# A vision block with routed experts: prefix counts by group totals and a 0/1 matrix, and a slot table built turned

**Trace summary.** One profiled execution on the slowest core, in us unless ns is written; L12 is line 12 of the kernel. 1 busy time (PEld: TensorE's weight loads), 2 busy tenths in 40 slices (PEclk: granted clock), 3 DMA queues, 4 the chain that ended last, 5 costly groups with the idle time before them and its releaser, 6 DMA issues.

```text
span 589.3 us, 13626 instructions
## 1 busy us (share of the span) xinstructions
PE 517.0 (88%) x4830; PEld 473.2 (80%) x4830; DVE 432.8 (73%) x1039; ACT 263.7 (45%) x439; POOL 218.7 (37%) x209
## 2 busy tenths in 40 slices
PE   2989687999999999999999485678999999999982
PEld 2989587898988988988988361448999999999982
DVE  7879967687786786786786767636776787787753
ACT  1223434354453443543543127308477477476550
POOL 0346520201102102012012015048778768776564
PEclk9989988999999999999999578879999999999997
DMA  8798626211201201202102048115647647547250
GB/s 204 177 210 226 175 73 146 48 36 19 53 23 30 53 16 38 53 6 48 44 9 53 2 122 225 42 35 165 135 98 173 137 84 172 120 92 159 25 170 32
DMA packets 61896, 54.93 MB, mean 93 GB/s; under 512 B 29090, under 2 KB 52450, under 8 KB 61068
## 3 DMA queue, kind: packets, MB, share of 16 engines
q1 hardware_dynamic: 52716, 45.99, 31.0%
q0 software_dynamic: 9152, 8.59, 8.7%
HBM read 39.28 MB, written 18.27 MB: 98 GB/s over the span
## 4 chain that ended last, share of the span: by engine, by line
PE 41%; DVE 21%; issue 9%; ACT 9%; SPq 5%; DMA 5%; DVEq 4%; POOL 3%; POOLq 1%; ACTq 0%
PE PS L1032 8%; PE PS L754 7%; PE PS L737 5%; DVE wide L1408 4%; DVEq L1286 4%; PE PS L1030 4%; PE PS L728 4%; ACT hTh L1227 3%; PE PS L745 3%; PE PS L747 2%; PE PS L746 2%; DVE hTl L1739 2%; DVE wide L1435 2%; DVE wide L1442 2%; PE PS L712 2%
## 5 line engine op out<-in xcount | busy, mean ns | idle before, releaser
L1814 POOL TENSOR_TENSOR rs<-ve,nhalf 111x1 f32<-111x1 f32 (+2 forms) x40 | 26.1, 654 | 229.7 <-DVE ve L1377 160.7
L1948 POOL DMA_INDIRECT running_sums<-ye,gid x42 | 72.4, 1724 | 32.7 <-DVE ye L1763 23.5
L1032 PE MATMUL PS<-w2hl,hTh 128*128 128x384 f32 (+1 forms) x288 | 82.7, 357 | 0.0
L1030 PE MATMUL PS<-w2hl,hTl 128*128 128x192 f32 (+1 forms) x288 | 73.5, 255 | 3.7 <-DVE hTl L1739 3.7
L1922 POOL DMA_INDIRECT xe<-routed_rows,gid x48 | 53.2, 1108 | 41.1 <-DVE gid L1704 26.9
L1030 PEld LDWEIGHTS PS<-w2hl,hTl 128*128 128x128 f32 (+1 forms) x288 | 53.7, 186 | 6.0 <-issue 5.1
L1007 PE MATMUL PS<-xeT,w1h 128*128 128x370 f32 x252 | 56.0, 330 | 0.0
L712 PE MATMUL PS<-xT,wh 128*128 128x222 f32 x264 | 46.9, 287 | 7.4 <-DVE xT L1391 7.4
L1032 PEld LDWEIGHTS PS<-w2hl,hTh 128*128 128x128 f32 (+1 forms) x288 | 52.9, 184 | 0.5
L1739 DVE TENSOR_TENSOR hTl<-hf,hTh 128x740 fp32r<-128x740 f32 x42 | 39.0, 928 | 18.6 <-ACT hTh L1227 17.6
L712 PEld LDWEIGHTS PS<-xT,wh 128*128 128x128 f32 x264 | 37.8, 198 | 9.6 <-issue 9.5
(11 more groups left out here) (248 smaller groups left out, 1281.2 us busy)
## 6 DMA issues: line engine op xcount, KB each, us to landing
wide<-x SPq DMA_DIRECT2D x24, 288.0 KB, 9.6
w1r<-L_ffn_W SPq DMA_DIRECT2D x16, 384.0 KB, 5.0
rel_scores<-wide SPq DMA_DIRECT2D x66, 73.0 KB
w2r<-L_ffn_W SPq DMA_DIRECT2D x8, 576.0 KB, 4.5
w1r<-L_ffn_W SPq DMA_DIRECT2D x16, 192.0 KB, 4.5
wide<-rel_scores SPq DMA_DIRECT2D x22, 111.0 KB, 2.3
out<-running_sums SPq DMA_DIRECT2D x1, 1776.0 KB, 7.7
h_tokens<-narrow SPq DMA_DIRECT2D x24, 72.0 KB, 2.8
```

What stands on the lines that cost most here:

```text
L1030: pe.matmul(PS[0:n, bank, 0:D], hTl[:, c, at], w2hl[:, c, 0, :], start=(c == 0), stop=False, skip_group_check=True)
L1032: last = pe.matmul(PS[0:n, bank, 0:2 * D], hTh[:, c, at], both(w2hl[:, c, :, :]), start=False, stop=(c == HC - 1), skip_group_check=True)
L1948: p_.indirect_dma_start(sums, at, ye[0:r, e % 2, n, :], None, bounds_check=B * T + NT * 128 - 1, oob_is_err=True, compute_op=ALU.add).then ...
```

**Old kernel.**

| what | value |
|---|---|
| median of 3 runs | 590.6 us (589.79 to 593.19) |
| the profiled execution: time, span | 591.15 us, 589.3 us |
| TensorE matmul busy | 517.0 us, 88% |
| VectorE busy | 432.8 us, 73% |
| ScalarE busy | 263.7 us, 45% |
| GpSimd busy | 218.7 us, 37% |
| mean granted TensorE clock | 0.948 of full speed |
| chain that ended last | PE 41%, DVE 21%, issue 9%, ACT 9% |

**Task.**

```python
logits = xf @ Wg
topv, topi = jax.lax.top_k(logits, K)          # K = 2, E = 8 experts
w = jax.nn.softmax(topv, axis=-1)
order = jnp.argsort(-w[:, 0])                  # best first choice goes first
e_ids = topi[order].reshape(T * K)
w_ord = w[order].reshape(T * K)
tok_rep = jnp.repeat(order, K)
oh = jax.nn.one_hot(e_ids, E, dtype=jnp.int32)
pos = (jnp.cumsum(oh, axis=0) * oh).sum(-1) - 1
keep = pos < cap                               # cap = 740
slot = jnp.where(keep, e_ids * cap + pos, E * cap)
buf = jnp.zeros((E * cap + 1, C)).at[slot].set(xf[tok_rep])
...
h = gelu(jnp.einsum('ecd,edh->ech', buf_e, W1) + b1[:, None, :])
out = jnp.einsum('ech,ehd->ecd', h, W2) + b2[:, None, :]
y = jnp.zeros((T, C)).at[tok_rep].add(y_assign)
```

**Patch.** Two parts of the routing are computed in another way. The count of kept tokens in earlier groups is now made from the totals of each group (three one-column matmuls, copied to SBUF by VectorE) and a constant 0/1 matrix `earlier` (three matmuls of 352 columns into the bank that holds the triangular product). The matrix is built by VectorE between the first two attention steps. The slot table is built with the destinations as stationary operand, 48 columns padded to 64, and the one-hot rows as moving operand; odd and even matmuls write two halves of the partitions. VectorE copies the result out, and one float32 matmul with `folded` adds the halves and turns the table. Besides, `ohv` is computed in another order of its axes, `valid` is written after `gid`, and 26 filler matmuls stand where there were 20.

```diff
+TB = -(-NG * 2 * E // 128)      # 3
+DP = 64
@@ TensorE
             pe.matmul(PS[0:G, 7, 0:NG * width], upperb[:, :], ab[...], start=True, stop=False, ...)
-            for g in range(NG):
-                one = ab[:, g:g + 1, :, :].rearrange("p a c e -> p a (c e)")
-                last = pe.matmul(PS[0:G, 7, (g + 1) * width:(NG + 1) * width].rearrange("p (a c) -> p a c", c=width),
-                                 onesb[:, :], bc(one, [G, NG - g, width]), start=False, stop=True,
-                                 skip_group_check=True)
+            for b_ in range(TB):
+                n = min(128, NG * width - 128 * b_)
+                last = pe.matmul(PS[0:n, 2, b_:b_ + 1], ab2[:, 128 * b_:128 * b_ + n], onesb[:, :],
+                                 start=(b_ == 0), stop=True, skip_group_check=True)
+            last.then_inc(s_tot, 1)
+            pe.wait_ge(s_totb, 1)
+            for b_ in range(TB):
+                n = min(128, NG * width - 128 * b_)
+                last = pe.matmul(PS[0:G, 7, 0:NG * width], bc(totals[0:n, b_:b_ + 1], [n, G]),
+                                 earlier[0:n, b_, :, :].rearrange("p g c -> p (g c)"),
+                                 start=False, stop=(b_ == TB - 1), skip_group_check=True)
             last.then_inc(s_pre, 1)
-            keep_warm(20, 1)
+            keep_warm(26, 1)
+            pe.wait_ge(s_pad, 1)
             for j in range(2 * NG):
                 pe.wait_ge(s_hot, 2 + j // NG)
-                last = pe.matmul(PS[:, 0, 0:E * NT], onehot[:, :, j], dest[:, :, :, j].rearrange("p e n -> p (e n)"),
-                                 start=(j == 0), stop=(j == 2 * NG - 1))
-            last.then_inc(s_tab, 1)
+                q0 = DP * (j % 2)
+                last = pe.matmul(PS[q0:q0 + DP, 0, 0:128], dest_all[:, :, j], onehot[:, :, j],
+                                 start=(j < 2), stop=(j >= 2 * NG - 2), skip_group_check=True)
+            last.then_inc(s_tabt, 1)
+            pe.wait_ge(s_tabc, 1)
+            pe.matmul(PS[:, 5, 0:E * NT], tableT[:, :], folded[:, :], start=True, stop=True,
+                      skip_group_check=True).then_inc(s_tab, 1)
@@ VectorE, at the start
+            v.memset(col_same[:, 0, :], 0.0)
+            dve.drain()
+            v.tensor_scalar(col_same[:, 0, E:2 * E], col_class[:, 0, 0:E], part_of[:, 1:2], None, ALU.is_equal)
+            v.tensor_scalar(col_same[:, 1, :], col_class[:, 0, :], part_of[:, 1:2], None, ALU.is_equal)
@@ VectorE, between step(0) and step(1) of attention
             v.tensor_copy(upperb[:, :], upper[:, :])
+            v.tensor_tensor(folded[:, :], ident[:, 0:E * NT], ident[:, DP:DP + E * NT], ALU.add)
+            for b_ in range(TB):
+                ch(v.tensor_scalar(earlier[:, b_, :, :],
+                                   bc(col_group[:, :].rearrange("p (g a) -> p g a", a=1), [128, NG, 2 * E]),
+                                   part_of[:, 0:1], float(8 * b_), ALU.subtract, ALU.is_gt))
+                ch(v.tensor_tensor(earlier[:, b_, :, :], earlier[:, b_, :, :],
+                                   bc(col_same[:, 1:2, :], [128, NG, 2 * E]), ALU.mult))
+                v.tensor_tensor(earlier[:, b_, :, :], earlier[:, b_, :, :],
+                                bc(col_same[:, 0:1, :], [128, NG, 2 * E]), ALU.add)
@@ VectorE, after step(1)
+            v.memset(dest_all[:, E * NT:DP, :], 0.0).then_inc(s_pad, 1)
@@ VectorE, routing
+            dve.wait_ge(s_tot, 1)
+            v.tensor_copy(totals[:, :], PS[:, 2, 0:TB]).then_inc(s_totb, 1)
             dve.wait_ge(s_pre, 1)
-            v.tensor_scalar(na[:, :], pre[:, NG, 0, :], -FAR, None, ALU.add)
-            ch(v.scalar_tensor_tensor(posx[:, :, :], pre[:, 0:NG, 0, :], -FAR, ab[:, :, 0, :], ALU.add, ALU.mult))
-            ch(v.tensor_tensor(posy[:, :, :], pre[:, 0:NG, 1, :], bc(na...), ALU.add))
-            ch(v.tensor_tensor(posy[:, :, :], posy[:, :, :], ab[:, :, 1, :], ALU.mult))
-            ch(v.tensor_tensor(pos[:, :, :], posx[:, :, :], posy[:, :, :], ALU.add))
+            ch(v.scalar_tensor_tensor(placed[:, :, :, :], pre, -FAR, ab[:, :, :, :], ALU.add, ALU.mult))
+            ch(v.tensor_tensor(pos[:, :, :], placed[:, :, 0, :], placed[:, :, 1, :], ALU.add))
...
-            ch(v.tensor_tensor(ohv[:, :, :].rearrange("p n (k g) -> p k g n", k=2), ...))
+            ch(v.tensor_tensor(ohv[:, :, :].rearrange("p n (k g) -> p n k g", k=2), ...))
...
+            dve.wait_ge(s_tabt, 1)
+            v.tensor_copy(tableT[:, :], PS[:, 0, 0:128]).then_inc(s_tabc, 1)
             dve.wait_ge(s_tab, 1)
-            v.tensor_scalar(valid[...], tab, 0.0, None, ALU.not_equal)      # moved behind gid
...
             v.tensor_tensor(gid[...], tid[:, :], tvoid[:, :], ALU.add).then_inc(s_gid, 1)
+            v.tensor_scalar(valid[...], tab, 0.0, None, ALU.not_equal)
```

More of the change, by code:

```diff
@@ L204, in build @@
         ab = piece(G, NG * 2 * E, BF16).rearrange("p (a b c) -> p a b c", a=NG, b=2)
-        na = piece(G, E)
-        posx = piece(G, NG * E).rearrange("p (a b) -> p a b", a=NG)
-        posy = piece(G, NG * E).rearrange("p (a b) -> p a b", a=NG)
+        placed = piece(G, NG * 2 * E).rearrange("p (a c b) -> p a c b", a=NG, c=2)
         pos = piece(G, NG * E).rearrange("p (a b) -> p a b", a=NG)
@@ L274, in build @@
         upperb = early("upperb", [G, G], BF16)
-        onesb = early("onesb", [G, G], BF16)
+        onesb = early("onesb", [G, 1], BF16)
+        col_group = early("col_group", [128, NG])
+        col_class = early("col_class", [128, 2, 2 * E])
+        col_same = early("col_same", [128, 2, 2 * E])
+        earlier = early("earlier", [128, TB, NG, 2 * E], BF16)
+        totals = early("totals", [128, TB], BF16)
+        folded = early("folded", [128, E * NT])
+        tableT = early("tableT", [128, 128])
         narrow_stage = ExitStack()
@@ L299, in build @@
         tvoid = piece(128, E * NT)
-        dest = piece(G, 2 * NG * E * NT, FP16).rearrange("p (e n j) -> p e n j", e=E, n=NT)
+        dest_all = piece(G, 2 * NG * DP, FP16).rearrange("p (s j) -> p s j", s=DP)
+        dest = dest_all[:, 0:E * NT, :].rearrange("p (e n) j -> p e n j", e=E)
         narrow_stage.close()
@@ L413, in build @@
         s_ab = sem("kept_classes_ready")
+        s_tot = sem("kept_totals_psum")
+        s_totb = sem("kept_totals_ready")
         s_pre = sem("kept_before_psum")
+        s_tabt = sem("turned_table_psum")
+        s_tabc = sem("turned_table_copied")
+        s_pad = sem("table_padding_ready")
         s_ohe = sem("choices_by_expert_ready")
@@ L934, in _ @@
                       start=True, stop=False, skip_group_check=True)
-            for g in range(NG):
-                one = ab[:, g:g + 1, :, :].rearrange("p a c e -> p a (c e)")
-                last = pe.matmul(PS[0:G, 7, (g + 1) * width:(NG + 1) * width].rearrange("p (a c) -> p a c", c=width),
-                                 onesb[:, :], bc(one, [G, NG - g, width]), start=False, stop=True,
-                                 skip_group_check=True)
+            ab2 = ab[:, :, :, :].rearrange("p g c e -> p (g c e)")
+            for b_ in range(TB):
[9 more added lines that the diff above has]
+                                 start=False, stop=(b_ == TB - 1), skip_group_check=True)
             last.then_inc(s_pre, 1)
-            keep_warm(20, 1)
+            keep_warm(26, 1)
+            pe.wait_ge(s_pad, 1)
             for j in range(2 * NG):
                 pe.wait_ge(s_hot, 2 + j // NG)
-                last = pe.matmul(PS[:, 0, 0:E * NT], onehot[:, :, j], dest[:, :, :, j].rearrange("p e n -> p (e n)"),
-                                 start=(j == 0), stop=(j == 2 * NG - 1))
-            last.then_inc(s_tab, 1)
+                q0 = DP * (j % 2)
[5 more added lines that the diff above has]
+                      skip_group_check=True).then_inc(s_tab, 1)
             def first_rows(half):
@@ L1625, in _ @@
             v.tensor_copy(upperb[:, :], upper[:, :])
+            v.tensor_tensor(folded[:, :], ident[:, 0:E * NT], ident[:, DP:DP + E * NT], ALU.add)
+            for b_ in range(TB):
+                ch(v.tensor_scalar(earlier[:, b_, :, :],
+                                   bc(col_group[:, :].rearrange("p (g a) -> p g a", a=1), [128, NG, 2 * E]),
+                                   part_of[:, 0:1], float(8 * b_),
+                                   ALU.subtract, ALU.is_gt))
+                ch(v.tensor_tensor(earlier[:, b_, :, :], earlier[:, b_, :, :],
+                                   bc(col_same[:, 1:2, :], [128, NG, 2 * E]), ALU.mult))
+                v.tensor_tensor(earlier[:, b_, :, :], earlier[:, b_, :, :],
+                                bc(col_same[:, 0:1, :], [128, NG, 2 * E]), ALU.add)
             ch(v.tensor_scalar(tokp[:, :], tok[:, :], float(FOLD), None, ALU.is_ge))
@@ L1664, in _ @@
             v.tensor_tensor(ab[:, :, 1, :], mp[:, :, :], t3, ALU.is_equal).then_inc(s_ab, 1)
+            dve.wait_ge(s_tot, 1)
```

(27 more changed lines are left out.)

**After the run.** Change in run time: +1.2%.

| | before | with the change |
|---|---|---|
| median, lowest to highest | 591.39 us (589.79 to 593.19) | 598.66 us (597.78 to 598.93) |
| ratio, 95% interval | | 1.0119 (1.0085 to 1.0153) |
| span of the profiled execution | 589.3 us | 595.9 us |
| mean granted TensorE clock | 0.948 | 0.946 |
| VectorE busy | 432.8 us | 436.6 us |

The account below looks back on a forecast made before the run. Both touched stretches were taken to lie on the chain that sets the end: 4.5 us saved in the routing against 5.0 us added by VectorE in attention, net plus 0.5 us, 591.0 us, range 588.5 to 593.8.

Parts of the forecast that it names:

- The gain in the routing: Routing, on the chain with nothing else running: a shorter wait for the slot table, 4.5 us saved in all.
- the cheaper prefix count: Routing: 22 prefix matmuls of 2.63 us become six matmuls and a tiny copy, about 1.4 us; 1.2 us saved.
- the positions: Routing: one operation of 352 elements and one of 176 replace the five that make the position; 0.7 us saved.
- the strided product `ohv`: Routing: the 264-element product takes 1.33 us writing with a stride, in order 0.45 expected; 0.9 us saved.
- Copying and turning the slot table: Routing, after the slot matmuls: the copy and float32 turn add 0.75 us.
- The 44 slot matmuls: Routing: from 5.19 us at clock 0.50 to about 3.0 at full clock, bounded by the second one-hot; 2.2 saved.
- The loss in attention: Between attention steps 0 and 1: nine VectorE operations of about 0.5 us and six drains add 5.0 us, none hidden.
- two terms behind it: Behind the building in attention: the prediction lists no clock loss or later loss beyond the 5.0 us added.
- The way to slower that was named: Slot matmuls still take 5.2 us, only 2.3 saved against 5.0 added: 593.5 us or a little more; slower overall 0.17.
- its two reasons: Slot matmuls: they stay at the lower clock, or two 64-column tiles gain nothing; either way still 5.2 us.

**Why the prediction was wrong.**

- **The gain in the routing was the step that failed: 4.5 us forecast, 0.06 measured.** The terms of the cheaper prefix count (1.2 us forecast, 1.15 measured), of the positions (0.7 and 0.73) and of the strided product `ohv` (0.9 and 0.71) were about right in size. Copying and turning the slot table cost 1.04 us instead of 0.75. The 44 slot matmuls were forecast to be done 3.0 us after the first one-hot, and took 6.8 us; that one term is 3.8 us, most of what the routing missed.

- **Why that term failed.** The prediction read the old pace, 0.118 us a matmul at granted clock 0.50, as one that the clock had set, and halved it. With the old form put back in the changed kernel, where filler matmuls keep the clock up, 44 slot matmuls took 5.17 us, from full clock down to half of it at an unchanged pace, against 5.19 us before at half of it. The clock was not the limit. In the new form the limit was the stride of the streamed (moving) operand: its neighbouring elements lie 88 bytes apart. With 128 of them a matmul took 0.298 us in one tile and 0.152 in two; with the elements side by side the same two tiles took 0.073 us, even at the lower clock. The old form streams only 48 elements at this stride, which at 2.3 ns each (0.298 us over 128) would come to 0.112 us, an estimate, of its 0.118. So the swap of the two operands, meant as a gain, put 128 strided elements where 48 had been streamed. For the old form this is argued and not shown, as its 128 weights lie 88 bytes apart too and nothing separated the two.

- The Trainium skill, SBUF — State Buffer, section "Door 1: The DMA port swizzle", says that SBUF is read at full bandwidth while consecutive accesses hit the same 16-byte line, and that each access to a new line costs extra. By that rule every one of these elements pays, as they lie 88 bytes apart; the traces agree with 0.152 us a matmul against 0.073 with the elements side by side.

- The Trainium skill, TensorEngine Tiling (Array Packing), section "Key Properties", says that tiles operate independently and can load and multiply in parallel. The trace agrees: 0.298 us a matmul in one tile, 0.152 in two.

- **The loss in attention (5.0 us forecast, none hidden) was right in kind, but two terms behind it were put at nothing.** The constant 0/1 matrix and the folding matrix are built by ten VectorE operations on the chain between the first two attention steps, and TensorE's first transposes behind them begin 4.66 us later, counted from the same event, the start of `wol` (the low half of the output weights). That is even a little less than forecast. But the longer wait also makes what comes behind it slower: TensorE's granted clock was at the lower level for 13.7 us instead of 6.8, and the next stretch of chain took 16.28 us instead of 15.40. Another 1.66 us came in later, in the attention loop and the threshold search, and their cause stays open. The span grew by 6.6 us where 0.5 was forecast: 4.4 us of the difference are the routing's, 2.5 these two terms, and the rest takes 0.9 off.

- **The main cause of the measured outcome is the place of the building:** VectorE work on the chain, about 4.7 us of it and 0.9 us of clock behind it, with a routing that gave nothing to set against it. The building put alone into the kernel before took 598.66 us, as much as the whole change; the changed kernel with the building moved to an earlier stretch where VectorE sat idle took 594.13 us, with the transposes on time again.

- **The way to slower that was named** (slot matmuls no faster than before, 593.5 us or a little more) pointed to the right stage, but its two reasons did not hold: the slot matmuls began at full clock, and the two tiles did gain. It had the matmuls no worse than 5.2 us, and only the operations' own time in attention.

- **What adds up.** With the building in the idle stretch and the old slot matmuls together, the kernel took 591.67 us, ratio 1.0002 to the kernel before. So undoing these two gives the whole loss back. The rest of the change is worth 2.4 us in the routing, and 2.7 us were lost again in the loop and the search.

**What to carry to other kernels.**

Constants for a late stage come nearly free where their engine is idle: the same ten operations cost 4.5 us more where they stood on the chain. Before a matmul's pace is put down to a low clock, look for a second reason that fits the same number, above all the stride at which its operands are read, and count how many strided elements are streamed: swapping stationary and moving operands changes that count, here from 48 to 128 a matmul.

**What was not expected of the hardware.**

- A pace that does not move with the clock: slot matmuls with 128 weights and 48 moving elements, both 88 bytes apart, take 0.118 us at granted clock 0.50 and the same at 1.00.
- A later restart kept TensorE longer at the lower clock, 13.7 us instead of 6.8, in every kernel that built the matrix on the chain, and 6.8 in all that did not.
- The turn of VectorE's loop over the attention steps became longer, though nothing in its body was changed. These are pieces of the chain between the same two loop steps, of the kernel before and then of the changed kernel:

```profile
186.19 0.14 issue
186.33 0.04 DVEq L1633
```

```profile
192.23 0.23 issue
192.47 0.04 DVEq L1674
```

A step takes 23.04 us instead of 22.92, and some 1.4 us come together over the nine steps of the loop. It is the same with the building alone in the kernel before, and with the building moved to the idle stretch. Whether it is the position of the code was not tried, and stays open, as does the rest of what is lost in the search, where the stretches of low clock fall differently from trace to trace.
